# Delta rule: key norms summed earlier, key factors taken from the sums, roots of the norms later

**Profiler page.** How to read it: one execution, slowest core, us unless ns; L and a number is a source line. 1 busy time by engine, 2 the same in 40 slices (tenths; PEclk the granted TensorE clock), 3 DMA queues, 4 the chain that set the end, 5 groups by cost and what they waited for, 6 DMA issues and landing times. The chain is left out here.

```text
span 2302.5 us, 26545 instructions
## 1 busy us (share of the span) xinstructions
PE 1963.2 (85%) x9860; PEld 1428.3 (62%) x9860; DVE 1457.0 (63%) x3232; ACT 842.1 (37%) x1348; POOL 157.4 (7%) x147
## 2 busy tenths in 40 slices
PE   6988888798995888998989999899998974777786
PEld 4868777455553557586675866757577572455464
DVE  3667666223222577867778677776867764767666
ACT  2434434111111544344543535444354421333342
POOL 2011010100002000000000000000000002012010
PEclk8989899899996889999999999999999986777787
DMA  3000000500002120302102011030211102000000
GB/s 134 6 14 10 6 5 3 196 0 9 1 0 82 36 47 10 56 20 47 38 15 52 29 37 38 15 70 10 37 38 35 30 1 73 7 12 15 7 5 5
DMA packets 132528, 72.14 MB, mean 31 GB/s; under 512 B 109808, under 2 KB 122672, under 8 KB 131408
## 3 DMA queue, kind: packets, MB, share of 16 engines
q1 hardware_dynamic: 132400, 70.44, 11.8%
HBM read 57.13 MB, written 13.11 MB: 31 GB/s over the span
## 5 line engine op out<-in xcount | busy, mean ns | idle before, releaser
L1286 PE MATMUL c_bank<-c_Y,c_NP 128*128 128x128 f32 x1536 | 179.5, 277 | 20.9 <-ACT c_Y L1439 20.9
L1286 PEld LDWEIGHTS c_bank<-c_Y,c_NP 128*128 128x128 f32 x1536 | 174.9, 192 | 26.5 <-issue 26.5
L1604 DVE TENSOR_TENSOR c_Y<-c_V,c_bank 128x512 f32<-128x512 f32 x192 | 131.9, 687 | 85.9 <-PE c_bank L1286 85.9
L1542 DVE SCALAR_TENSOR_TENSOR c_cv<-c_pad,c_wcqk,c_cv 128x1024 f32<-128x1024 f32 x96 | 122.3, 1280 | 9.5 <-ACT c_cv L1416 8.7
L1210 PE MATMUL c_bank<-c_xT,c_wqk 128*128 128x512 f32 x256 | 118.5, 607 | 9.1 <-ACT c_zs L1435 5.5
L1542 DVE SCALAR_TENSOR_TENSOR c_cv<-c_pad,c_wcv,c_cv 128x1024 f32<-128x1024 f32 x96 | 122.5, 1283 | 4.9 <-ACT c_cv L1416 2.3
L1579 DVE SCALAR_TENSOR_TENSOR c_NP<-c_NP,c_cj,c_bank 128x256 f32<-128x256 f32 x256 | 104.8, 476 | 29.0 <-ACT c_NP L1445 29.0
L1278 PE MATMUL c_bank<-c_NP,c_Tb 128*128 128x256 f32 x512 | 122.1, 397 | 0.0
L1362 PE MATMUL c_bank<-c_wout,c_yT 128*128 128x256 f32 x512 | 121.7, 384 | 0.0
L1210 PE MATMUL c_bank<-c_xT,c_wv 128*128 128x512 f32 x256 | 111.9, 595 | 3.6 <-DVE c_acc L1632 3.6
L1167 POOL TENSOR_TENSOR c_V<-c_Y 128x512 f32<-128x512 f32 x32 | 39.9, 1247 | 1095.8 <-ACT c_Y L1439 1095.8
(11 more groups left out here) (406 smaller groups left out, 3922.3 us busy)
## 6 DMA issues: line engine op xcount, KB each, us to landing
b_wup<-b_in_wup SPq DMA_DIRECT2D x4, 1280.0 KB, 13.8
c_wqk<-c_in_wqk SPq DMA_DIRECT2D x9, 512.0 KB, 3.1
c_wv<-c_in_wv SPq DMA_DIRECT2D x8, 512.0 KB, 3.2
c_wz<-c_in_wz SPq DMA_DIRECT2D x8, 512.0 KB, 4.6
c_wout<-c_in_wout SPq DMA_DIRECT2D x8, 512.0 KB, 3.4
diagonal_blocks<-c_NP SPq DMA_DIRECT2D x64, 64.0 KB, 2.0
c_A<-diagonal_blocks SPq DMA_DIRECT2D x8, 512.0 KB, 3.6
c_NP<-no_blocks SPq DMA_DIRECT2D x32, 128.0 KB, 4.5
```

What stands on the lines that cost most here:

```text
L1286: last = pe.matmul(banks[n % 4][:, b * P:(b + 1) * P], lhsT(h, 4 * q + b), rhs(h, 4 * q + b), start=True, stop=True)
L1542: dve.scalar_tensor_tensor(cv[:, m % 2], pad[:, m % 2, :, t:t + S], w, cv[:, m % 2], ALU.mult, ALU.add)\
L1604: dve.tensor_tensor(rr(Y, h, q), rr(V, h, q), four(banks[n % 4][:, :]), ALU.subtract).then_inc(s["y_ready"], 1)
```

**Timings so far.**

- time, median of 3 runs: 2301.04 us
- the profiled execution's own time: 2304.39 us
- its span in the profile: 2302.5 us
- TensorE matmul busy: 1963.2 us, 85%
- VectorE busy: 1457.0 us, 63%
- ScalarE busy: 842.1 us, 37%
- GpSimd busy: 157.4 us, 7%
- mean granted TensorE clock: 0.905 of full

**Task.**

```python
mixed = silu(causal_conv(x @ W_qkv.T))            # 4 taps
q, k, v = split(mixed)                            # 16 key heads, 32 value heads, 128 wide
l2n = lambda t: t / jnp.maximum(jnp.linalg.norm(t, axis=-1, keepdims=True), 1e-12)
q, k = (l2n(q), l2n(k))
beta = jax.nn.sigmoid(b)
...
A = -(jnp.einsum('bhnid,bhnjd->bhnij', k_beta, kc) * decay) * strict
Tm = solve_triangular(eye - A, eye, lower=True, unit_diagonal=True)
... # attn = (q k^T) * decay, state recurrence over chunks
normed = core * jax.lax.rsqrt(mean(core * core) + EPS) * norm_w * jax.nn.silu(z)
return normed @ W_out.T
```

**Modification.** The third group of norms is issued between the fourth and the fifth `C_ps` quad, the fourth directly behind the eighth quad; the log decays and grams of the next round follow without a wait for the last copy, which now stands behind the first five of them. VectorE itself limits the sums of squares from PSUM into SBUF and takes their reciprocal for `cj`, without the root. ScalarE's root of the norms comes behind the RMS root and reads SBUF; its reciprocal is taken on VectorE ahead of `decayed`. Gram 0 waits for no root any more, gram 1 for the sums to have left bank 7. The wait for the last addition to `acc` moves from the end of a round to the projection that reuses that bank.

```diff
+                if m == QK + 3 and r:                       # project
+                    pe.wait_ge(s["acc_step"], at(r - 1, B, B))
...
-                if u == 0:                                   # gram
-                    pe.wait_ge(s["root_ready"], at(i, 1, 1))
+                if u == 1:
+                    pe.wait_ge(s["sums_ready"], at(i, 1, 1))
...
                 for n in range(8):                           # round_ on TensorE
+                    if more and n == 4:
+                        norms(i + 1, 2)
                     pe.wait_ge(s["y_ready"], at(i, 24, 16 + max(n + 1, min(n + 5, 8))))
                     if n >= 4:
                         pe.wait_ge(s["C_ready"], at(i, 8, n - 3))
                     items("C_ps", n, lambda h, b: NP[:, h, b, 1, :], lambda h, b: Y[:, h, b, :])
                 pe.wait_ge(s["out_loaded"], at(i, 16, 16))
-                pe.wait_ge(s["C_ready"], at(i, 8, 8))
                 if more:
-                    norms(i + 1, 2)
                     norms(i + 1, 3)
                     for n in range(AHEAD + 2):
                         decays_and_grams(i + 1, n)
+                pe.wait_ge(s["C_ready"], at(i, 8, 8))
...
-                pe.wait_ge(s["acc_step"], at(i, B, B))
...
             def take_root(r):                                # ScalarE
-                act.wait_ge(s["norms_ps"], at(r, QK, QK))
-                act.activation(root[:, :, :, :].rearrange("p k q b -> p (k q b)"), banks[7][:, 0:QK * B], ACT.Sqrt)\
-                    .then_inc(s["root_ready"], 1)
+                act.wait_ge(s["sums_ready"], at(r, 1, 1))
+                act.activation(of_norms(0), sums[:, :], ACT.Sqrt).then_inc(s["root_ready"], 1)
...
-                if more:                                     # round_ on ScalarE
-                    take_root(i + 1)
                 act.wait_ge(s["var_ready"], at(i, 2, 2))
                 act.activation(f[:, 1], f[:, 0], ACT.Sqrt).then_inc(s["rms_ready"], 1)
                 if more:
+                    take_root(i + 1)
                     for n in range(AHEAD + 2):
                         decays(i + 1, n)
...
             def factors(r):                                  # VectorE
-                link = Linked(dve, s["norm_step"], 3 + KB, r)
-                dve.wait_ge(s["root_ready"], at(r, 1, 1))
-                link(dve.tensor_scalar(nrm[:, 0], root[:, :, :, :], TINY, None, ALU.max))
-                link(dve.reciprocal(nrm[:, 1], nrm[:, 0]))
-                link(dve.tensor_tensor(nrm[:, 2], nrm[:, 1], nrm[:, 1], ALU.mult))
+                dve.wait_ge(s["norms_ps"], at(r, QK, QK))
+                dve.tensor_scalar(sums[:, :], banks[7][:, 0:QK * B], TINY * TINY, None, ALU.max).then_inc(s["sums_ready"], 1)
+                dve.wait_ge(s["sums_ready"], at(r, 1, 1))
+                dve.reciprocal(of_norms(2), sums[:, :]).then_inc(s["norm_step"], 1)
+                dve.wait_ge(s["norm_step"], at(r, NORM_STEPS, 1))
                 dve.wait_ge(s["gates_used"], r + 1)
                 for k in range(KB):
-                    link(dve.tensor_tensor(cj[:, 2 * k:2 * k + 2, :], betaR[:, 2 * k:2 * k + 2, :], spread(nrm[:, 2, k, 0, :], 2), ALU.mult))
-                link.close()
+                    dve.tensor_tensor(cj[:, 2 * k:2 * k + 2, :], betaR[:, 2 * k:2 * k + 2, :], spread(nrm[:, 2, k, 0, :], 2), ALU.mult)\
+                        .then_inc(s["norm_step"], 1)
+                dve.wait_ge(s["norm_step"], at(r, NORM_STEPS, 1 + KB))
+
+            def inverse_roots(r):
+
+                dve.wait_ge(s["root_ready"], at(r, 1, 1))
+                dve.reciprocal(of_norms(1), of_norms(0)).then_inc(s["norm_step"], 1)
...
                 dve.wait_ge(s["f_step"], at(i, F_STEPS, F_STEPS))   # round_ on VectorE, ahead of decayed
+                if more:
+                    inverse_roots(i + 1)
```

More of the change, by code:

```diff
@@ L996, in layer1_delta_rule @@
         sq = sb("sq", [P, 2, B, S])
-        root = sb("root", [P, KB, 2, B])
+        sums = sb("sums", [P, QK * B])
         nrm = sb("nrm", [P, 3, KB, 2, B])
@@ L1022, in layer1_delta_rule @@
             qk_loaded v_loaded z_loaded out_loaded gates_used proj_ready pad_ready tap0_ready conv_step cv_ready silu_ready sq_ready norms_ps
-            root_ready rms_ready csqa_ready norm_step gcrow_ps E_ready GP_ps NP_ready gathered elim_step Tb_placed diag_cleared
+            sums_ready root_ready rms_ready csqa_ready norm_step gcrow_ps E_ready GP_ps NP_ready gathered elim_step Tb_placed diag_cleared
             vt_ps V_ready z_ps z_ready MT_ps MT_ready apply_ps y_ready C_ps C_ready csq_ready s2_ready
@@ L1035, in layer1_delta_rule @@
         SIDE = 16
+        NORM_STEPS = KB + 2
         rows_loaded = s["even_rows_loaded"], s["odd_rows_loaded"]
@@ L1043, in project_banks, with of_norms @@
             return banks[a], banks[b]
+        def of_norms(k):
+            return nrm[:, k].rearrange("p k q b -> p (k q b)")
         def rr(t, h, q):
@@ L1582, in round_ @@
             def round_(i, more):
+                dve.wait_ge(s["norm_step"], at(i, NORM_STEPS, NORM_STEPS))
                 dve.tensor_copy(qinv[:, :, :, :], nrm[:, 1:3, :, 1, :]).then_inc(s["f_step"], 1)
@@ L1651, in _ @@
             factors(0)
+            inverse_roots(0)
             for n in range(8):
```

**After the run.** Run time went down by 1.1%.

The changed kernel takes 2276.55 us, median of 4 runs (2274.76 to 2281.39); the kernel before 2304.41 us, median of 4 runs (2299.54 to 2310.2), one run more than above. The ratio is 0.9888, 95% interval 0.9869 to 0.9907. The profiled execution took 2275.36 us, its span is 2273.5 us.

A forecast was written before the change was run, and what follows sets the result against it. Between two rounds a chain, not an engine's work, was taken to bound the kernel: late norms, root, log decays, table load, exponentials. Some 17 us from 7 passages plus 1 us for the last addition, 18 us, gave 2283 us, between 2275 and 2293.

The forecast's parts named there:

- the norms leave the path and the variance sets it: Between rounds: norms end before the variance; from there 3.1 us to the decayed products, at about 1752.5 us, 2.4 us earlier.
- the third of the four norm groups goes between the products: On TensorE: the third group should fit where it waits for ScalarE's copies, 1.81 us idle before the last two products.
- the key factors end in time: Between rounds: key factors, one reciprocal and two products, end before the decayed products start; the added reciprocal falls into a wait.
- 17 us for seven passages: Passages between rounds: decayed products start 2.4 us earlier in each, so 7 passages bring some 17 us.
- what follows moves along: Behind the passage: decayed products, scaling, output and elimination start from there and should move with the earlier start.
- 1 us for the wait for the last addition: TensorE's 0.9 us wait in each passage goes, but VectorE's elimination waits for the same addition; 1 us counted in all.
- the sum of 18 us: Whole kernel: some 17 us from 7 passages and 1 us from the wait for the last addition.
- a way to a slower kernel: Third group, some 2 us, misses the gap, delaying the last four products and variance while grams run at low clock; 2306 us.

The follow-up runs named there:

- the order alone: Kernel before with only TensorE's order changed: third norm group after the fourth product, fourth behind the eighth, last-copy wait behind next decays and grams; 2287.91 us against 2303.77, ratio 0.9929.

**Why the prediction was right, and where its terms were off.**

**The main cause** of the gain is one wait in TensorE's program, met in each of the seven passages from one round to the next. TensorE did not start the last two of the four groups of norms (the key norms' sums of squares) of the next round until the copy of the running round's last product was out, and in that 1.69 us it idled. Moving this wait alone, behind the first log decays and grams (key products) of the next round, with everything else as before, took the kernel from 2303.96 to 2284.22 us, and shortened the stretches between the variance of the running round's output and the next round's first decayed product (gram times decay), in all seven passages, from 41.56 to 23.69 us; the whole change has them at 20.97. That is more than seven times 1.69 us (11.8): the two groups also took 3.63 us in every passage where they had taken 3.7 to 4.4, with TensorE's clock falling on their end. How the rest divides is not shown.

**That the norms leave the path and the variance sets it: right.** In the last passage the norms ended 1.6 us behind the variance before and 2.4 us ahead of it after. The forecast put 3.1 us from the finished variance to the decayed products (two roots, the table load, two exponentials, handovers); the last passage took 2.82 (1720.95 to 1723.77 us), and from the variance's start all seven took 2.99 or 3.00. The two exponentials took 1.09 us together instead of 1.2, the roots 0.34 instead of 0.4, and the handovers half of the 0.2. The Trainium skill ("ScalarE: Activation LUTs", "What ACT_TABLE_LOAD costs") puts the load itself at about 1283 ns; the 1.28 us of this trace agree. The drain of about 1380 ns that it adds for each switch is not seen here: the exponential starts 0.02 us behind the load.

**That the third of the four norm groups goes between the products: it fits, but it is not needed.** The last two products still start when ScalarE's copy allows, as the forecast said. But with both groups behind the products and the wait gone, the kernel took 2277.87 us against 2276.55, and the stretches 21.40 us against 20.97.

**That the key factors end in time: right, and they end in time over the root as well.** With the factors taken from the sums and the later root alone the kernel was no faster (ratio 1.0008). With TensorE's order changed, the old factors kept, and only the first gram freed from waiting for the root, the stretches fell to 20.59 us and the kernel took 2286.42 us; with the new factors and roots added to that it took 2286.18. So of this part only the first gram's release counts, 3.7 us over the stretches (24.31 us with the order alone): TensorE works in order, and the second log decay stood behind that gram. In time only 1.5 us of it showed, inside the intervals; 5.5 us went back in the stretch from the first decayed product to the end of the round (216.79 to 222.29 us).

**17 us for seven passages: the term was too small, 20.6.** It was seven times the last passage's 2.4. That passage saved 2.66, because the chain behind the variance is 0.3 us shorter than forecast, 1.8 us over seven. It is also of the shorter kind (5.66 us before); three of the seven took 6.24 to 6.35 us before, 1.9 us more together. In those, TensorE was granted 0.55 to 0.56 of its clock in the stretch, in the others 0.70.

**That what follows moves along: right but for 5.4 us.** From the first decayed product to the end of the round four of the seven passages took 32.33 us instead of 30.97. TensorE waits there with little to do, and in these four its clock fell in the middle of the decayed products; the forecast let what follows move along unchanged. Granted clock and busy time of TensorE in the changed kernel's second passage, in steps of 2 us; the columns are the stretch, its length, busy time, count, granted clock, share of DMA and GB/s:

```profile
1036.00:1038.00 2.00, 1.41 (x7) 1.00 0.00 0
1038.00:1040.00 2.00, 1.13 (x4) 1.00 0.00 0
1040.00:1042.00 2.00, 0.60 (x2) 1.00 0.00 0
1042.00:1044.00 2.00, 1.38 (x3) 0.56 0.00 0
1044.00:1046.00 2.00, 2.00 (x7) 0.59 0.00 0
1046.00:1048.00 2.00, 0.98 (x6) 1.00 0.00 0
```

The gram behind the first decayed products, 1.13 us at full clock in the other three passages, takes 2.07 here, and the decayed products behind it wait. Before, the fall lay inside the passage, on the grams behind the norms (granted 0.57, then 0.50):

```profile
1748.50:1750.00 1.50, 1.50 (x16) 1.00 0.00 0
1750.00:1751.00 1.00, 1.00 (x7) 0.57 0.00 0
1751.00:1752.00 1.00, 1.00 (x4) 0.50 0.00 0
1752.00:1753.00 1.00, 1.00 (x4) 0.50 0.00 0
1753.00:1754.00 1.00, 1.00 (x5) 0.73 0.00 0
1754.00:1755.00 1.00, 1.00 (x7) 1.00 0.00 0
```

0.50 is the lower of the two levels, 1.2 GHz, and 1.00 the upper, 2.4. The Trainium skill ("TensorE: Matmul & The Clock Gate", "Part 1: The HAM clock gate") says that "the default state is throttled, and activity releases the throttle"; the traces agree in that each fall here comes behind stretches with idle time. They do not tell which: the first passage after has 0.58 us busy of 2.00 in its gap (905 to 907 us) and kept 1.00. Nor is the 5.4 us a fixed price of the shorter passage: with the third norm group put back in front of the fourth, the fall lay inside the passage and the stretch behind took 216.8 us in all, as before the change; with the old wait for the last addition put back instead, two of the seven passages were long, not four.

**1 us for the wait for the last addition: the term was too small, 4.7.** I let it count for little because VectorE's elimination waits for the same addition. But VectorE's first value product behind the elimination waited for TensorE, which has the projections, the output gates and one more projection to do first: VectorE idled 0.83 to 0.86 us ahead of it in six rounds before, 0.07 to 0.09 after. Putting this wait back alone made the stretch from elimination to first value product 31.99 us instead of 31.21 in six rounds, and the kernel 2286.18 us, 9.6 us over the changed kernel; only the 4.7 us of the rows are shown to be this wait's.

**What is not the change's.** In the profiled pair, 3.3 us had gone before phase c, the changed part, began, and another 1.95 ahead of its first round, where the kernel with one wait moved, its code there unchanged, saved as much (69.69 us against 71.62). The 4.6 us between first value product and first update lie in rounds with a low clock (0.85 to 0.93 of full in four rounds before, 0.90 to 0.93 in two after). Such rounds appear in every kernel run here, at changing places: that stretch summed to between 169.74 and 176.14 us over the eight kernels, one profiled execution each. Whether the change shifts them is open.

So both terms of the sum of 18 us were too small, and a cost was not foreseen: 20.6 and 4.7 us gained, 5.4 given back, 19.9 us in all. That the rows come out near the 18 us is in part luck: the three misses largely offset each other. The rest of the 29.0 us between the two profiled spans are the 5.2 us that phase c starts its first round earlier and the 4.6 us of the stretch with a changing clock, less 0.7 in the last round and after it.

**What to carry to other kernels.**

When an in-order engine idles ahead of work that a later chain needs, look first at what its wait protects: here it protected banks that the norms did not use, and moving that one line brought most of what the larger change brought. Price a repeated passage by all its occurrences, not by one, and follow a wait on each engine that has it: VectorE waited for the same addition, yet TensorE's later start set the first value product. A stretch made as short as its chain allows leaves the other engines idle, and the clock may take part of it back.

**What the runs showed of the hardware that was not expected.**

TensorE's clock fell behind the shortened passage, too: with the third norm group among the products and the first gram released the passages were the shortest of all (2.94 us), at full clock in all seven, and in four of seven the stretch from the first decayed product to the end of the round took 1.36 us more, as in the changed kernel. With the first gram still waiting for the root, all seven took 30.97 us; so they did with that gram released but the third group right in front of the fourth, where the clock fell inside five of the passages (0.50 to 0.58) and these took 2.99 to 3.21 us all the same. So a fall cost 1.36 us in one place and at most 0.22 in the other. What sets where it falls is not shown.

The forecast had a low clock only as a way to a slower kernel; it was a part of what was gained, since the passages before ran at 0.55 to 0.70 of the clock, and of what was given back.
